# First attention layer by pairs of key heads, each head of a pair on its own row group of the array

## What was changed

A batch is worked in two stages of four key heads each, so there are eight stages in place of four batches. The heads of a stage form two pairs; the first head of a pair lies in partitions 0 to 63 and the second in 64 to 127, with no zeros between them. A score matmul takes 51 rows and 224 columns of one head; consecutive matmuls alternate between the two halves of the array. The row pass takes 48 rows and 500 columns for each head, 21 blocks a stage, some of them in pieces of 32 or 64 queries: 14 matmuls for 7 blocks. TensorE takes two steps at a time: scores of two tiles, rows, the weighing of two tiles, rows. Four buffers of probabilities replace two. The transposed maxima are written back by ScalarE's queue, in two transfers for each stage. Batch 0's keys and the first half of its queries no longer go through DRAM: matmuls with 0/1 matrices place the pieces, and ScalarE and VectorE copy them to SBUF. The test of whether the mask is all zeros is shared by ScalarE and VectorE, and loads are reordered.

```diff
-EARLY_ROWS = 10
-ROWS_AT = {9: 3, 10: 4, 11: 3, 0: 4, 1: 4, 2: 3, 3: 4, 4: 4, 5: 4, 6: 4, 7: 4, 8: 1}
-OTHERS_AT = {1: [("den", -1, 0)], 2: [("turn", 1, 0), ("turn", 1, 1)], 3: [("kv", 3, 0)], 4: [("out", -1, 0)],
-             5: [("kv", 3, 1)], 8: [("kv", 3, 2)]}
+EARLY_ROWS = 6
+ROWS_AT = (2, 2, 1, 2, 2, 1, 2, 2, 1, 2, 2, 2)
+ROW_ORDER = (0, 4, 1, 5, 2, 6, 3)
 NEG_STEP = 9
...
-        if t == NEG_STEP:
-            units.append((t, 0, "neg", 1, 0))
-        others = OTHERS_AT.get(t, [])
-        units.append((t, 0) + mine[0])
-        units += [(t, 1) + row for row in mine[1:2]]
-        units += [(t, 2) + unit for unit in others]
-        units += [(t, 2) + row for row in mine[2:]]
-    return units
+    for s in range(-2, STAGES + 1):
+        late, early = iter(range(EARLY_ROWS, ROWS)), iter(range(EARLY_ROWS))
+        for t in range(NT):
+            m, rows = (s + 2, early) if t >= NEG_STEP else (s + 1, late)
+            mine = [(s, t, 0, "row", m, next(rows)) for _ in range(ROWS_AT[t])]
+            if t == NEG_STEP:
+                mine.insert(1, (s, t, 0, "neg", s + 1, 0))
+            units += mine
+            units += [(s, t, 1) + unit for unit in others_at(s, t)]
+    return [unit for unit in units if there(*unit[3:5])]
 
 
 FRONT_UNITS = front_order()
+
+
+def row_runs(i):
+
+    runs = []
+    for h in range(2):
+        first = (i - 3 * h) * P
+        if not 0 <= first < QC:
+            continue
+        at, end = max(first, HALF * h), min(first + P, HALF * h + PW)
+        while at < end:
+            j = (at - HALF * h) // QW
+            room = min(end, HALF * h + (j + 1) * QW) - at
+            place = at - first
+            width = P if room == P else HALF if i == 3 else 32
+            runs.append((h, j, slice(at, at + width), slice(place, place + width)))
+            at += width
+    return runs
...
+        def rows_of_head(h, count):
+
+            return slice(HALF * h, HALF * h + count)
+
+        def store_k(sp, par):
 
             for r in range(3):
                 slots, count = slots_of(K_PIECES, r)
-                for h, on in enumerate(HEADS):
-                    sp.dma_start(k_scr[par, h, slots, :, at].rearrange("s d x -> d s x"),
-                                 k_piece[on, r:r + 1, at].to_broadcast([KD // 2, count, at.stop - at.start]))\
-                      .then_inc(k_out, 16)
-
-        def load_k(sp, par, part):
-
-            at = chunk(part)
+                sp.dma_start(k_scr[par, slots].rearrange("s d x -> d s x"),
+                             k_piece[:, r:r + 1].to_broadcast([KD, count, S])).then_inc(k_out, 16)
+
+        def load_k(sp, par, p):
+
             for h in range(2):
-                sp.dma_start(ks[par][h * HROWS:(h + 1) * HROWS, :, at], k_view[par, h, :, :, at])\
-                  .then_inc(k_in[part], 16)
-
-        def load_q(sp, b):
+                sp.dma_start(ks[par][rows_of_head(h, HROWS), 2 * p:2 * p + 2].rearrange("p j s -> p (j s)"),
+                             k_view[par, h, :, 2 * p * S:(2 * p + 2) * S]).then_inc(k_in[p], 16)
+
+        def load_q(sp, b, p):
 
             for h in range(2):
-                sp.dma_start(q[b][h * HROWS:(h + 1) * HROWS, :, h * QW:(h + 1) * QW], q_view[h, b])\
-                  .then_inc(q_in[b], 16)
+                sp.dma_start(q[b][rows_of_head(h, HROWS), p, HALF * h:HALF * h + PW].rearrange("p (j n) -> p j n", j=2),
+                             q_view[h, b, p]).then_inc(q_in[b], 16)
 
...
                 sp.dma_start(dst[:], src).then_inc(loaded, 16)
             for dst, src in ((wkv, a["wkv"]), (bkv, a["bkv"])):
                 sp.dma_start(dst[:], src).then_inc(kv_loaded, 16)
-            for c in range(NKV):
-                sp.dma_start(ctx_t[0][:, :, chunk(c)], ctx_view[0][:, :, chunk(c)]).then_inc(ctx_first[c], 16)
+            sp.dma_start(ctx_t[0][:, :, chunk(0)], ctx_view[0][:, :, chunk(0)]).then_inc(ctx_first[0], 16)
+            sp.dma_start(place[:].rearrange("p w r j m -> p (w r j m)").bitcast(I32), a["place"]).then_inc(place_in, 16)
+            sp.dma_start(ones_rows[:], a["ones_rows"]).then_inc(place_in, 16)
+            sp.dma_start(ctx_t[0][:, :, chunk(1)], ctx_view[0][:, :, chunk(1)]).then_inc(ctx_first[1], 16)
+            for g in range(PAIRS):
+                sp.dma_start(mask[:, g], a["mask0"][:, g]).then_inc(mask_in[g], 16)
+            sp.dma_start(ctx_t[0][:, :, chunk(2)], ctx_view[0][:, :, chunk(2)]).then_inc(ctx_first[2], 16)
+            sp.dma_start(ident[:], a["ident"]).then_inc(ident_in, 16)
+            store_q(sp)
             sp.dma_start(ctx_t[1][:], ctx_view[1]).then_inc(ctx_in, 16)
-            sp.dma_start(mask[:], a["mask0"]).then_inc(mask_in, 16)
-            store_q(sp, 0)
-            sp.wait_ge(split_done, 1)
-            store_k(sp, 0, PARTS_IN[0])
...
+        def place_queries(pe):
+
+            pe.wait_ge(place_in, 32)
+            pe.wait_ge(q_lo, 1)
+            for j in range(2):
+                for r in range(3):
+                    mm = pe.matmul(ps[:, ACC, j * QW:(j + 1) * QW], place[:, 1, r, j], qp[:, r, columns(0)],
+                                   start=(r == 0), stop=(r == 2))
+            mm.then_inc(q_place_mm, 1)
+
+        def place_keys(pe, c):
+
+            pe.wait_ge(split_done, c + 1)
+            if c == 2:
+                pe.wait_ge(k_place_act, 1)
+                pe.wait_ge(k_place_dve, 1)
+            for j in range(2):
+                for r in range(3):
+                    mm = pe.matmul(ps[:, PLACE_BANKS[c][j], 0:SC], place[:, 0, r, j], k_piece[:, r, chunk(c)],
+                                   start=(r == 0), stop=(r == 2))
+            mm.then_inc(k_place_mm, 1)
+
...
+            pe.wait_ge(ones_set, 3)
+            keep_clock(pe, ps[:, ACC, 0:QC], dense[:, 0:P], dense[:], 9)
             pe.wait_ge(loaded, 48)
             query_rows(pe, 0)
+            query_rows(pe, 1)
             pe.wait_ge(kv_loaded, 32)
-            for c in range(NKV):
-                kv_chunk(pe, 0, c, EARLY_KV[0][c])
-            pe.wait_ge(q_add, G)
-            query_rows(pe, 1)
+            kv_chunk(pe, 0, 0, FRONT[0])
+            place_queries(pe)
+            kv_chunk(pe, 0, 1, FRONT[1])
             pe.wait_ge(q_add, 2 * G)
-            for c in range(NKV):
-                kv_chunk(pe, 1, c, EARLY_KV[1][c])
-            pe.wait_ge(kv_read, NKV)
-
+            place_keys(pe, 0)
+            place_keys(pe, 1)
             pe.wait_ge(abs_done, 1)
-            pe.matmul(ps[0:1, ACC, 0:1], mask_sum[:], ones[:], start=True, stop=True).then_inc(flag_mm, 1)
+            pe.wait_ge(most_done, 1)
+            pe.wait_ge(q_place_act, 1)
+            pe.wait_ge(q_place_dve, 1)
+            for g in range(PAIRS):
+                mm = pe.matmul(ps[0:1, ACC, 0:1], mask_sum[:, g:g + 1], ones[:], start=(g == 0), stop=(g == PAIRS - 1))
+            mm.then_inc(flag_mm, 1)
+            pe.wait_ge(kv_read, 2)
             pe.wait_ge(flag_done, 1)
 
...
+            split_last(dve, chunk(0), 1)
+            split_rest(dve, 0, chunk(1), 2)
+            split_last(dve, chunk(1), 2)
+            key_copies(dve, 0)
+            dve.wait_ge(mask_in[0], 16)
+            dve.tensor_reduce(mask_sum[:, 0:1], mask[:, 0], AX_X, ALU.max, apply_absolute_value=True)\
+               .then_inc(most_done, 1)
+            key_copies(dve, 1)
             dve.wait_ge(flag_mm, 1)
-            dve.tensor_scalar(flag[:], ps[0:1, ACC, 0:1], 0.0, None, ALU.is_gt).then_inc(flag_done, 1)
-
+            dve.tensor_scalar(flag[:], ps[0:1, ACC, 0:1], 0.0, None, ALU.is_equal).then_inc(flag_done, 1)
+
+        def key_copies(dve, c):
+
+            dve.wait_ge(k_place_mm, c + 1)
+            dve.tensor_scalar(ks[0][:, 1, chunk(c)], ps[:, PLACE_BANKS[c][1], 0:SC], ones_rows[:], None, ALU.add)\
+               .then_inc(k_place_dve, 1)
...
+        def store_neg(act, m):
+
+            act.wait_ge(negt_done, m + 1)
+            n, p = divmod(m, 2)
+            for h in range(2):
+                act.dma_start(q[n][HALF * h + HROWS:HALF * h + MROWS, p],
+                              neg_t[3 * NEG_UNITS * h:3 * NEG_UNITS * (h + 1)]).then_inc(neg_in, 16)
+
...
                 at, n = tokens(t)
-                if t == 0 and pair == 0:
-                    pe.wait_ge(neg_in, 16 * (b + 1))
-                    pe.wait_ge(k_in[NKV - 1], 32 * (b + 1))
-                    if b == 0:
-                        pe.wait_ge(ones_in, 32)
-                        pe.wait_ge(kv_read, 2 * NKV)
-                unit = UNITS * b + 2 * t + pair
+                unit = NT * s + t
+                if t == 0:
+                    pe.wait_ge(neg_in, 32 * (s + 1))
+                    if s == 0:
+                        pe.wait_ge(k_place_act, NKV)
+                        pe.wait_ge(k_place_dve, NKV)
+                    if s == 1:
+                        pe.wait_ge(ones_in, 64)
                 if unit >= 2:
                     pe.wait_ge(probs_done, unit - 1)
```

(177 more changed lines are left out.)

421 lines of the change are left out of this document (195 added, 226 removed).

## What the kernel has to compute

```python
q = (x @ Wq + bq)      # 56 x (8 key heads, 4 groups, 8)
k = (ctx @ Wk + bk)    # 1500 x (8 heads, 8)
v = (ctx @ Wv + bv)
scores = einsum('bkgld,bksd->bkgls', q, k) / sqrt(8) + mask
attn = softmax(scores, axis=-1)
out = einsum('bkgls,bksd->bkgld', attn, v)
x = layernorm(out @ Wo + bo + x)
...   # a recurrent mixing layer, a latent attention with an MLP, a second recurrent mixing layer
```

## Baseline

| what | value |
|---|---|
| time, median of three runs | 463.53 us |
| time of the profiled execution | 462.34 us |
| its span on the slowest core | 460.5 us |
| first layer: first row maximum starts | 32.1 us |
| first layer: last row maximum starts | 183.4 us |
| 32 to 79 us (rows of batch 0): busy PE, DVE, ACT | 43.90, 35.52, 8.05 us of 47; granted clock 0.68 |
| 79 to 217 us (scores of four batches): busy PE, DVE, ACT | 133.49, 83.26, 90.18 us of 138; clock 0.99 |
| 217 us to the end (later layers) | 243.5 us |

### Its profile

The page is one execution under the profiler, slowest core; times in us unless marked ns, Lnnn a source line. Parts: engine busy times, 40 slices in busy tenths (PEclk is TensorE's granted clock), DMA queues, the critical chain, the costliest instruction groups (busy, mean ns, idle before and its releaser), DMA issues. The chain is left out here.

```text
span 460.5 us, 7459 instructions; the slowest of 8 cores (452.7 to 460.5 us)
## 1 busy us (share of the span) xinstructions
PE 403.5 (88%) x2719; PEld 250.0 (54%) x2719; DVE 240.8 (52%) x525; ACT 191.9 (42%) x322; POOL 70.3 (15%) x99
## 2 busy tenths in 40 slices
PE   3959898999999999998789978699999959899873
PEld 2428665433343343333479946445556638699752
DVE  1328587666878778110556924355455410369541
ACT  1542003557646645878034013155545342431121
POOL 9215105002300000000101700200100010105300
PEclk9975596899999999999599979899999999999989
DMA  7958662813612100000299900210100000000000
GB/s 174 320 126 206 172 153 48 267 36 89 168 42 69 36 1 0 3 1 1 73 295 309 307 1 1 84 47 22 49 0 1 1 6 1 0 2 2 0 1 20
DMA packets 23241, 36.09 MB, mean 78 GB/s; under 512 B 6472, under 2 KB 17048, under 8 KB 22808
## 3 DMA queue, kind: packets, MB, share of 16 engines
q1 hardware_dynamic: 23198, 35.54, 27.4%
HBM read 29.91 MB, written 5.57 MB: 77 GB/s over the span
## 5 line engine op out<-in xcount | busy, mean ns | idle before, releaser
L698 DVE TENSOR_REDUCE part_max<-ps_a 128x1 f32<-128x500 f32 x168 | 104.5, 671 | 32.0 <-PE ps_a L575 30.5
L666 ACT ACTIVATE probs<-ps_a 128x896 f32<-128x896 f32 (+1 forms) x96 | 85.1, 916 | 44.0 <-PE ps_a L537 43.0
L575 PE MATMUL ps_a<-ks,q 96*128 96x500 bf16 (+1 forms) x192 | 67.6, 433 | 9.0 <-DMA ks<-k_scr 6.7
L537 PE MATMUL ps_a<-q,ks 99*128 99x448 bf16 (+1 forms) x192 | 52.6, 362 | 1.0 <-ACT probs L666 0.3
L556 PE MATMUL ps_a<-probs,vp 128*32 128x224 f32 (+1 forms) x768 | 46.3, 359 | 0.6 <-ACT probs L666 0.6
L575 PEld LDWEIGHTS ps_a<-ks,q 96*128 96x128 bf16 (+1 forms) x192 | 20.0, 123 | 39.7 <-DVE part_max L698 14.9
L2114 DVE CUSTOM_DVE_ANT_0 f_masked<-ps_c,f_mp 112x432 f32<-112x432 f32 x32 | 18.2, 605 | 29.5 <-PE ps_c L1966 29.5
L556 PEld LDWEIGHTS ps_a<-probs,vp 128*32 128x32 f32 (+1 forms) x768 | 20.0, 109 | 24.1 <-issue 16.3
L257 PE MATMUL ps_a<-ctx_t,wkv 128*128 128x500 f32 x48 | 26.3, 692 | 4.5 <-DMA ctx_t<-in_ctx_t 4.0
L120 PEld LDWEIGHTS ps_a<-wkv 128*128 128x128 f32 x104 | 27.0, 273 | 5.2 <-issue 2.7
L537 PEld LDWEIGHTS ps_a<-q,ks 99*128 99x128 bf16 (+1 forms) x192 | 16.7, 102 | 22.6 <-ACT probs L666 8.1
(11 more groups left out here) (296 smaller groups left out, 641.0 us busy)
## 6 DMA issues: line engine op xcount, KB each, us to landing
ctx_t<-in_ctx_t SPq DMA_DIRECT2D x3, 1500.0 KB, 11.1
ks<-k_scr SPq DMA_DIRECT2D x24, 187.5 KB, 3.6
kept_mlp_w<-in_mlp_w SPq DMA_DIRECT2D x2, 1024.0 KB, 8.8
k_scr<-k_piece SPq DMA_DIRECT2D x6, 281.2 KB, 4.7
ctx_t<-in_ctx_t SPq DMA_DIRECT2D x3, 500.0 KB, 7.3
mask<-in_mask SPq DMA_DIRECT2D x1, 1500.0 KB, 16.6
k_scr<-k_piece SPq DMA_DIRECT2D x8, 187.5 KB, 5.1
c_context<-in_ctx_t SPq DMA_DIRECT2D x4, 375.0 KB, 3.3
```

Of the source, the lines that this page charges most:

```text
L537: mm = pe.matmul(out, ks[par][0:MROWS, 2 * pair + i, at], q[b][0:MROWS, 2 * pair + i], start=True, stop=not with_mask)
L575: mm = pe.matmul(out, q[n][0:SROWS, j, cols], ks[which][0:SROWS, j, chunk(c)], start=True, stop=not with_mask)
L666: act.activation(probs[t % 2][0:n, pair].rearrange("p i h n -> p i (h n)"), ps[0:n, bank:bank + 2, 0:PW], ACT.Exp).then_inc(probs_done, 1)
L698: dve.tensor_reduce(part_max[:, r, c:c + 1], ps[:, bank, 0:SC], AX_X, ALU.max).then_inc(row_read, 1)
```

## Measured

The edit cost 7.9% of the run time.

The changed kernel takes 499.48 us (median of four runs, 498.19 to 509.71) against 465.53 us for the kernel before on the same chip (median of four, 461.16 to 483.40): a ratio of 1.079, with a 95% interval of 1.070 to 1.088. The forecast was 432 us. A program on all eight cores has a slower state in some of its executions; the 483.40 us of the kernel before and the profiled 509.71 us of the changed kernel are such executions, and the ratio leaves them out.

The account below looks back on a forecast made before the run. TensorE bound the kernel before; VectorE would bind the changed one. First exponential at 53 us, seven periods of 17 us to 172, the last work to 186, 31 us under 217: 463.5 - 31 = 432 us, range 418 to 452.

Parts of the forecast that it names:

- the forecast's start at the slowest core's 217 us: First layer of the kernel before: last accumulator read at 217.24 us, from which the forecast took off 31 us.
- TensorE bound the scored stretch, 34.6 us a batch: Kernel before, 78.80 to 217.24 us: TensorE sets the pace once scoring has begun, 34.6 us for each of four batches.
- Row groups overlap and halve the streaming, up to 9.5 us a batch: Score and row matmuls: they stream in about half the time, saving up to 9.5 us of TensorE a batch.
- VectorE then binds, 15 us per half batch, 17 us with the handover: Stages after the first exponential: VectorE sets the pace at 15 us per half batch, in seven periods of 17 us.
- Two microseconds per stage for the handover of the maxima: Between stages: 2 us allowed for the maxima's transposition and DMA, which now come eight times.
- First exponential at 53 us: Start of the first layer: first reduction about 28 us, then 25 us more, so first exponential at 53.
- The 21 blocks, key copies and the handing over: From first reduction to first exponential: 21 row blocks, key copies and handing over the maxima take 25 us.
- The named way to the other side: Row and score matmuls: 32-column pieces and groups of 48 or 51 rows don't overlap, 478 us; slower had chance 0.06.

## Review

### Why the prediction was wrong

The forecast was 432 us, 31 us faster; the kernel got 34 us slower.

The main cause is the handover of the row maxima, which became a wait. Each stage's scores need the transposed maxima of all its rows, by way of VectorE, a TensorE transposition and a DMA. The change made eight such handovers of four and halved the time of the three steps that hid each. TensorE stood 14.0 to 16.4 us for them in all, at six of the eight, and its clock fell behind the longer waits. With the scores made independent of the maxima, the kernel took 471.9 us instead of 499.5 us. With the context of batch 2 loaded earlier as well it took 463.8 us, the time of the kernel before (464.0 us on that chip). Together these two waits, with the clock that falls behind them, are the whole loss against the kernel before.

They are not the whole miss. The forecast was off by 67 us, and the two waits explain 36 us of it. The other 32 us stay without them: the first exponential came 4 us later than forecast (57 us for 53), batch 0 took 50 us and batch 1 44 us where 34 us each had been forecast, and batches 2 and 3 together took 61.5 us where the forecast had 65. That is 27 us in medians of the cores; 4 us more come from the forecast's start at the slowest core's 217 us, where the median core read at 213 us.

- **TensorE bound the scored stretch, 34.6 us a batch.** This was an average over unlike batches. They take 40.5, 37.2, 34.8 and 24.3 us on core 0; the last has no rows left to compute, the third only 30 of 42 blocks. A batch of 42 blocks, without key and value projections and at full clock, takes 37.2 us before and 33.8 us in the changed order without the waits: 3.4 us is what the change earns in such a batch. The windows (busy PE, PEld, DVE, ACT, POOL, clock, DMA share, GB/s) are batch 1 of the kernel before and batch 2 of the changed one without the waits:

```profile
116.78:153.95 37.17, 35.74 (x312) 14.28 (x311) 29.73 (x53) 22.00 (x26) 2.27 (x2) 1.00 0.28 63
```

```profile
154.83:188.65 33.82, 30.35 (x397) 14.44 (x396) 30.31 (x60) 21.05 (x26) 0.66 (x1) 1.00 0.04 8
```

- **Row groups overlap and halve the streaming, up to 9.5 us a batch.** Half right. Four heads' scores for a tile took 0.34 us of TensorE instead of 0.54 us, 4.8 us a batch. Row blocks took 0.31 instead of 0.34 us, 1.3 us a batch, since most blocks run alone and their matmuls are 384 ns long in the mean, as before. Fewer rows of the array in use did not lower the clock as such: it stood at 1.00 for 40 us on end once the waits were gone. Whether a fallen clock returns later under such matmuls was not tried.
- **VectorE then binds, 15 us per half batch, 17 us with the handover.** Not supported after the start. Cutting every reduction to half its columns took 9.5 us of VectorE's time out of batch 2 and shortened it by 1.5 us only. That a batch of 42 blocks at full clock without the waits took 33.8 us, close to twice 17 us, is luck: the forecast had 30 us of VectorE and 4 us of handover in it, and the run has no handover and another limit.
- **Two microseconds per stage for the handover of the maxima.** This is the step that failed. From issue to the first score matmul a handover took 2.65 us on idle DMA engines and 6.4 us beside keys and inputs of the next layer; TensorE stood 4 to 5 us at such a place, and its clock then read 0.50 for the next 8 us of uninterrupted work on core 2. Moving the handover two steps earlier, with no other edit, gave back 15 us (484.1 us). The stages took 22.8 us each ((244.5 - 61.8) / 8) where 17 us had been forecast, and 19.5 us with both waits gone ((212.5 - 56.8) / 8). That price was written as a constant; it is a deadline, and it depends on how long a step is and on what else the DMA queues carry.
- **First exponential at 53 us.** Measured 61.8 us, 14.6 us sooner than before instead of 26. The first reduction came at 24 us on most cores, sooner than the forecast 28. The 21 blocks, key copies and the handing over, forecast as 25 us, took 37 us. Without the wait for the maxima the first exponential came at 57.1 us, so 4.7 us of this are the first handover; in the rest the clock reads 0.50 for much of the time on core 0 and VectorE waits for TensorE.
- **A term that was missing: what moves behind the start.** Of the 168 row blocks the kernel before reduces 52 ahead of its first exponential on core 0, the changed one 27; the other 25 come back in batches 2 and 3, where the kernel before has 30 and none, and the changed one 42 and 14. Keys and values of batch 2 move into batch 0, and those of batch 3 from batch 0 into batch 1. A stop of 5 to 7 us for batch 2's context appeared in the first stage (TensorE from 66 to 72.4 us on core 5). Loading it earlier alone gave 494.1 us, 5 us back. With both waits gone, batch 1 took 41.9 us on cores whose clock was 1.00, against 37.2 us before and 33.8 us for a batch of the same run without projections: the projections moved into it cost 8.1 us and turn a gain into a loss of 4.7 us. Batch 0 has as many blocks and projections as before (44 to 46 blocks against 45) and still took 46.3 to 54.9 us, against 40 to 42 us. Its clock was 0.84 on the quickest core and 0.67 on the slowest, and up to 4.5 us of the context stop remained: the loss there is waiting and clock, not moved work.
- **The named way to the other side** was that the narrow pieces do not overlap. They do. The kernel was slower for another reason, so 6% for slower was far too little.

What the low clock costs is known in part only. In one execution without the two waits, batch 1 took 41.9 us at a clock of 1.00 on core 3 and 49.5 us at 0.79 on core 5, with the same work and the same longest wait: 7.6 us. But filling the waits for the maxima with dense matmuls cost what it won (501.5 us), and no run held the clock without touching the waits, so its share of the 36 us stays open.

### What to carry to other kernels

Halving the unit of work doubles the number of handovers and halves the time that hides each one. Before pricing the work saved, take the longest chain from one stage to the next (here reduction, transposition, DMA, scores) and compare it with the length of the steps that cover it after the change, with the DMA traffic of that moment. Divide a stage's time by batch or step before using it as a period: start and end batches differ from those in between. And an earlier start is worth nothing by itself where the work left out ahead of it comes back later.

### What the runs showed of the hardware

- The same two transfers of 3 KB each took 2.65 us from issue to the first dependent matmul when the DMA engines' share was 0.00 (core 5, 184 to 192 us) and 6.4 us when it was 1.09 (core 5, 106 to 112 us).
- Eight matmuls of 48 rows, 32 output columns and 500 streamed columns took 0.41 us together on core 5 of the changed kernel, where a single one of 128 output columns takes 0.38 us: pieces in different row and column groups ran side by side.

```profile
179.25 0.41 PE L672 MATMUL ps_a<-ks,q 48*32 48x500 bf16 x8
...
182.53 0.38 PE L672 MATMUL ps_a<-ks,q 48*128 48x500 bf16 x1
```

- After the gap that ended at 115 us on core 2 the clock stayed at 0.50 to 128 us, although TensorE was fully busy from 116 to 124 us. On core 5 the gap of 0.78 us at 187 us left the clock at 1.00.
- The same gap need not have the same effect. In one execution without the two waits, TensorE waited 1.71 us for ScalarE in batch 1 on cores 3 and 5; the clock stayed at 1.00 on the one and read 0.50 for 12 us on the other.
